# A graph-attention kernel on 8 cores: another order of every engine's work, other PSUM banks, waits and fillers

## The chip, the cores and the metric

The kernel runs on the eight cores of one Trainium2 chip. Each core works on its own two of the sixteen samples; the adjacency matrix and the weights are the same for all, and no core speaks to another. The time is the device time of the slowest core, in microseconds (us); the median of three executions is taken.

## The reference

Cut to what matters (B=16 samples, N=512 nodes, C=128 features, H=256, 8 heads of 16):

```python
r = relu(x @ mlp1_w + b1)                                # 512 x 256
h = r @ W_fc; f1 = h @ a[:256]; f2 = h @ a[256:]
att = softmax(leaky_relu(f1[:, None] + f2[None, :]), axis=2)
r = elu(elu(att @ h)) + r
r = relu(r @ mlp2_w + b2)                                # 512 x 128
h = r @ W_hand                                           # the same, under the mask
att = softmax(where(adj > 0, leaky_relu(f1 + f2), NEG))
r = relu(elu(elu(att @ h)) + r)
x = layernorm(x + r)
q, k, v = split(x @ w_qkv)                               # 8 heads
t = softmax(where(adj > 0, q @ k.T / 4, NEG)) @ v
y = layernorm(x + t) * g1 + be1
y = layernorm(y + relu(y @ w1 + m1) @ w2 + m2) * g2 + be2
x = layernorm(x + y)
```

## The kernel before

A core holds both samples (s = 0, 1) at once. Nodes lie in four tiles of 128; with 128 partitions a sample's `[512, C]` array is one tile of 128 x 512. Each of five engines has a list of steps written out by hand, and runs it strictly in that order; semaphores join the lists. A step is a small function called with (sample, part). The lists are what the change edits.

TensorE (PE). `begin` waits for a zeroed tile and then runs `keep_busy(WARM_UP, ...)`: 128x128x128 bf16 matmuls of zeros, whose result nobody reads. `keep_busy` (L1436) is called twice more before: 8 fillers ahead of the first real matmul, 8 near the end. Then, for each sample: `hidden1` (L1508, x @ mlp1_w), `project1` (L1515, four tiles), `rows_of_f1` (L1521, transposes a maximum), `rows_of_factors1`, `attend1(s, t, half)` (L1535, att @ h for one node tile and one half of the keys), `transpose_gat1`, `hidden2` (L1550), `rows_of_f2` (L1568), `project2` (L1560), `rows_of_terms2`, `attend2` (L1581), `transpose_x1`, `project_qk` (L1602), `project_v` (L1608). `spread_params` (L1445) spreads rows over partitions with matmuls of one row. `bound_products(0..4)` and DVE's `bound_scores(0..4)` work out, beside all this, whether a cheap softmax is safe. The last part is attention over heads: 16 steps a sample of `scores(s, k)` (L1633 adds the mask on TensorE for some, L1635 the product), `attend_heads` (L1648), `transpose_heads`, and the feed-forward part `transpose_y1`, `feed_hidden` (L1666), `feed_out` (L1672), in three parts a sample. `released(...)` is a bare wait, put where a bank must be free.

VectorE (DVE). `prepare_fc` (L909), `prepare_heads` (L930, L932), `relu_out1` (L975), `column_masks` (L943, the mask from the transposed adjacency), `row_masks` (L938), `local_max1` (L980), `arguments1`, `weights1` (L1001, one tile of attention weights), `normalise1` (L1007, L1009), `residual0` (L1014), `row_flags`, `neighbour_max` (L1024), `arguments2` (L1033), `mask_arguments2` (L1104), `normalise2` (L1039, L1043), `mask_scores` (L1201), and, in the tail, `statistics`, `scale_half` (L1157), `weight_half`, `finish_half`, `residual2` (L1220).

ScalarE (ACT) evicts PSUM and takes exponentials: `copy_h1` (L632), `factors1` (L640), `positive1`, `elu_twice1`, `keep_rows` (L730 to L732), `low_branch2` (L671), `exp_att2` (L677), `exp_scores` (L724). GpSimd (POOL) has `finish_gat1` (L462), `mask_arguments2` (L502), `low_part` (L526), `add_bias2` (L537), `stack` (a DMA), `inverse_deviation` (L512, L517), `affine1`. SyncE (SP) issues loads, the stacking DMAs and the stores.

`BANK` gives each PSUM result one of eight banks, so two results in one bank are ordered by the last reader of the first. Before, `R2_rows` of sample 0 shares bank 4 with `gat1_2` of sample 1, which is why TensorE's list has this:

```python
rows_of_terms2(0, 1)
rows_of_terms2(0, 0)
released("low2_ready", 0, 4, 4)
attend1(1, 2, 0)
```

Of the kernel before, what the change touches and what calls it, by code (L numbers as in the profile page):

```python
# [65 lines left out]
    ("a_hand", 0): 7,  # L66
# [5 lines left out]
WARM_UP = 32  # L72
# [16 lines left out]
def gnn_kernel(nc, x, x_cols, adj_rows, adj_cols, mlp1_wc, mlp2_w, W_fc, W_hand, w_qkv, w1, w2, row_params, out):  # L89
# [4 lines left out]
    with ExitStack() as ctx:  # L94
# [58 lines left out]
        out2 = each("out2", [P, N])  # L153
# [178 lines left out]
        def _(sp):  # L332
# [61 lines left out]
            load_weights()  # L394
            load_x(0)
            stack(0, 1, 0)
            load_x(1)
            stack(0, 0, 0)
            load_range()
            stack(0, 1, 1)  # L400
# [18 lines left out]
        def _(pool):  # L419
# [157 lines left out]
            stack(1, 1, 1)  # L577
            stack(1, 0, 2)
# [3 lines left out]
            add_bias2(1)  # L582
            residual1(0, 1)
            residual1(0, 2)
            affine1(0, 0, 1)
            inverse_deviation(0, 1, 1)
            inverse_deviation(0, 2, 0)
            affine1(0, 1, 0)
            inverse_deviation(0, 1, 2)
            affine1(0, 1, 1)  # L590
            affine1(0, 2, 0)
            affine1(0, 2, 1)
            inverse_deviation(0, 2, 1)
            inverse_deviation(1, 1, 0)
            inverse_deviation(0, 3, 0)
# [6 lines left out]
            affine1(1, 1, 0)  # L602
            affine1(1, 1, 1)
            affine1(1, 2, 0)
            inverse_deviation(1, 2, 0)
            affine1(1, 2, 1)
            inverse_deviation(0, 3, 2)
            inverse_deviation(1, 2, 1)
            inverse_deviation(1, 2, 2)
            inverse_deviation(1, 3, 0)  # L610
# [1335 lines left out]
```

## Time and profile before

| | before |
|---|---|
| device time, median of 3 (lowest, highest) | 145.58 us (145.41, 145.61) |
| the profiled execution's own time | 145.4 us |
| its span, slowest core (core 1) | 143.6 us |
| its spans, all cores | 138.9 to 143.6 us |
| busy on core 1: PE, DVE, ACT, POOL | 116.9, 107.9, 77.3, 56.0 us |

The span runs from a core's first instruction to its last. The granted clock is that of TensorE: 1.00 stands for 2.4 GHz, 0.50 for 1.2 GHz. The eight cores run the same program, so two of them side by side are an experiment in themselves: where their clocks differ, so does their time. Line numbers are those of the kernel before.

### The profile page before, as it was taken

To read this page: it belongs to the slowest core of one execution; us is meant where nothing else is said; L and a number is where in the kernel's file an instruction comes from. 1 tells how busy PE (TensorE), PEld (TensorE's weight loads), DVE (VectorE), ACT (ScalarE), POOL (GpSimd) and SP (SyncE) were. 2 spreads that over 40 slices of the span, in tenths; PEclk is the share of its full clock that TensorE was granted. 3 is DMA by queue.
4 is the path that set the end of the run, shared out by engine and by line. 5 is a ranking of instruction groups with operands and counts; after the bars stand their busy time and mean duration, and the time that the engine had idled before them with its cause. 6 is when DMAs were issued, how large, how long until landed. Compare 5 with 4: busy or idle time off the path is not lost.

```text
span 143.6 us, 2556 instructions; the slowest of 8 cores (138.9 to 143.6 us)
## 1 busy us (share of the span) xinstructions
PE 116.9 (81%) x861; PEld 80.7 (56%) x861; DVE 107.9 (75%) x299; ACT 77.3 (54%) x138; POOL 56.0 (39%) x102
## 2 busy tenths in 40 slices
PE   7998989989994997564549889999999999985400
PEld 7556758875673892332439755557554758543200
DVE  0068591698899669795992578899989789888883
ACT  3123411580229775342852698987979898832300
POOL 7992000030006330347870004031225555498983
PEclk9999996999997799999995999999999999999955
DMA  4999300000000000004651000059100000000002
GB/s 130 249 294 283 105 0 5 0 2 0 0 0 0 5 2 0 0 0 116 189 157 56 0 2 7 0 168 252 25 0 5 0 0 0 5 4 32 18 2 91
DMA packets 6080, 7.92 MB, mean 55 GB/s; under 512 B 689, under 2 KB 5169, under 8 KB 5810
## 3 DMA queue, kind: packets, MB, share of 16 engines
q1 hardware_dynamic: 5458, 6.82, 17.0%
q0 software_dynamic: 192, 0.52, 1.4%
q10 hardware_dynamic: 416, 0.40, 1.1%
q8 instruction: 7, 0.11, 0.3%
q14 instruction: 7, 0.06, 0.1%
HBM read 4.07 MB, written 0.52 MB: 32 GB/s over the span
## 4 chain that ended last, share of the span: by engine, by line
PE 47%; DVE 22%; ACT 10%; issue 8%; DMA 6%; POOL 4%; SPq 1%; POOLq 1%; DVEq 0%; ACTq 0%
PE side L1648 6%; PE sc L1635 6%; DMA probs<-in_adj_cols_dram 6%; DVE probs L1201 5%; PE side L1535 5%; PE side L1581 5%; PE sc L1633 3%; PE side L1464 3%; PE sc L1535 3%; DVE low L1024 3%; PE side L1550 3%; ACT low L671 2%; PE side L1515 2%; ACT probs L724 2%; DVE low L1104 2%
## 5 line engine op out<-in xcount | busy, mean ns | idle before, releaser
L1635 PE MATMUL sc<-Qs,Ks 99*128 99x256 bf16 x128 | 23.4, 274 | 0.2
L1201 DVE TENSOR_TENSOR probs<-sc,neg_heads 128x1024 f32<-128x1024 f32 x18 | 21.3, 1219 | 1.4 <-PE sc L1635 1.4
L724 ACT ACTIVATE probs<-probs 128x1024 f32<-128x1024 f32 x18 | 18.8, 1054 | 3.0 <-DVE probs L1201 2.8
L1648 PE MATMUL side<-probs,v 128*32 128x256 f32 x224 | 15.0, 385 | 0.1
L724 ACT ACTIVATE probs<-sc 128x1024 f32<-128x1024 f32 x14 | 14.3, 1030 | 0.6 <-PE sc L1635 0.6
L1635 PEld LDWEIGHTS sc<-Qs,Ks 99*128 99x128 bf16 x128 | 11.3, 98 | 5.7 <-ACT probs L724 1.6
L1633 PE MATMUL sc<-neg_heads,ident_bf 128*128 128x256 bf16 x56 | 13.2, 274 | 1.2 <-ACT probs L724 1.1
L517 POOL TENSOR_TENSOR rstd<-var,minus_half 128x1 f32<-128x1 f32 (+2 forms) x20 | 13.5, 676 | 1.6
L512 POOL TENSOR_SCALAR var<-mv 128x1 f32<-128x1 f32 (+2 forms) x20 | 4.9, 247 | 23.5 <-DVE mv L1150 23.5
L1535 PE MATMUL side<-h,att 128*128 128x257 f32 x40 | 11.9, 439 | 2.1 <-ACT low L671 2.1
L462 POOL TENSOR_TENSOR pos<-pos,neg 128x512 f32<-128x512 f32 x3 | 3.8, 1269 | 22.3 <-ACT neg L656 22.3
L1535 PEld LDWEIGHTS side<-h,att 128*128 128x128 f32 x40 | 8.7, 229 | 3.8 <-ACT low L671 2.3
L1581 PE MATMUL side<-h,att 128*128 128x129 f32 x48 | 8.2, 332 | 2.3 <-ACT att L677 1.7
L502 POOL TENSOR_TENSOR low<-low,neg_T 128x512 f32<-128x512 f32 x4 | 4.5, 1157 | 13.5 <-DVE low L1033 13.5
L1648 PEld LDWEIGHTS side<-probs,v 128*32 128x32 f32 x224 | 5.9, 109 | 5.8 <-issue 2.2
L1581 PEld LDWEIGHTS side<-h,att 128*128 128x128 f32 x48 | 7.4, 239 | 3.0 <-ACT att L677 2.4
L1633 PEld LDWEIGHTS sc<-neg_heads,ident_bf 128*128 128x128 bf16 x56 | 5.6, 100 | 4.2 <-ACT probs L724 2.3
L1515 PE MATMUL side<-Wfc,out 128*128 128x258 f32 x28 | 6.8, 383 | 0.6 <-DVE out L975 0.6
L1535 PE MATMUL sc<-h,att 128*128 128x257 f32 x24 | 7.2, 444 | 0.0
L1150 DVE BATCH_NORM_AGGREGATE mv<-stat 128x2 f32<-128x6 f32 x32 | 4.7, 172 | 3.2
L1515 PEld LDWEIGHTS side<-Wfc,out 128*128 128x128 f32 x28 | 5.2, 190 | 2.0 <-ACT h L632 0.9
L909 DVE CUSTOM_DVE_ANT_0 probs<-sc,Wfc 128x256 f32<-128x256 f32 x4 | 1.7, 424 | 6.1 <-DMA Wfc<-in_L_gnn_W_fc_dram 6.0
(239 smaller groups left out, 266.3 us busy)
## 6 DMA issues: line engine op xcount, KB each, us to landing
Ks<-att SPq DMA_DIRECT2D x10, 128.0 KB, 2.4
Qs<-att SPq DMA_DIRECT2D x10, 128.0 KB, 3.2
probs<-in_adj_cols_dram SPq DMA_DIRECT2D x1, 1024.0 KB, 8.6
probs<-in_adj_rows_dram SPq DMA_DIRECT2D x1, 1024.0 KB, 11.6
xT<-in_x_cols_dram SPq DMA_DIRECT2D x2, 256.0 KB, 4.5
x_nat<-in_x_dram SPq DMA_DIRECT2D x2, 256.0 KB, 6.5
Wfc<-in_L_gnn_W_fc_dram ACTq DMA_DIRECT2D x1, 256.0 KB, 5.7
Qs<-att POOLq DMA_DIRECT2D x2, 128.0 KB, 3.0
```

The costliest lines, as they stand in the source:

```text
L502: nc.gpsimd.tensor_tensor(low[s][:, j, :], low[s][:, j, :], neg_T[:, j, :], ALU.add).then_inc(S[f"argm2_{j // 2}_ready"][s], 1)
L512: nc.gpsimd.tensor_scalar(var[i][s][:, t], mv[i][s][:, t, 1], EPS, None, ALU.add).then_inc(made, 1)
L517: nc.gpsimd.tensor_tensor(rstd[i][s][:, t], var[i][s][:, t], minus_half[:, t], ALU.pow).then_inc(made, 1)
L724: nc.scalar.activation(probs[:, u % 2, e, :], src, ACT.Exp, scale=SCALE).then_inc(S["probs_ready"][s], 1)
L1150: nc.vector.bn_aggr(mv[i][s][:, t, :], stat[i][s][:, t, :]).then_inc(S[step][s], 1)
L1201: nc.vector.tensor_tensor(probs[:, u % 2, e, :].rearrange("p (j i) -> p j i", i=HN), keys_of(sc[k % 2][:, :, :]), neg_heads[:, :, h * HN:( ...
L1515: last = nc.tensor.matmul(side(f"h1_{t}", s)[:, 0:2 + H], out1[s][:, k, t * P:(t + 1) * P], Wfc[:, k, :], start=(k == 0), stop=(k == HC - 1))
L1535: last = nc.tensor.matmul(side(f"gat1_{t}", s)[:, 0:H + 1], att[s][:, j, t * P:(t + 1) * P], h1[s][:, j, 2:], start=(j == 0), stop=(j == T ...
L1581: last = nc.tensor.matmul(side(f"gat2_{i}", s)[:, k * (C + 1):(k + 1) * (C + 1)], att[s][:, j, t * P:(t + 1) * P], h2[s][:, j, 2:], start= ...
L1633: nc.tensor.matmul(dst[:, j, :], ident_bf[:, :], neg_heads[:, j, queries], start=True, stop=False)
L1635: last = nc.tensor.matmul(dst[:, j, :], Ks[s][:, g * GH + e, j * P:(j + 1) * P], Qs[s][:, g * GH + e, queries], start=not on_tensor(s, k), ...
L1648: last = nc.tensor.matmul(side(f"acc_{u}", s)[e * STRIP:(e + 1) * STRIP, 0:HN], v[s][:, j, g, e, :], probs[:, u % 2, e, j * HN:(j + 1) * H ...
```

## The change

No arithmetic is changed; the instructions of all engines are the same but for the fillers. What changes:

- `BANK` is new for nearly every name. `R2_rows` of sample 0 is in bank 5, `gat1_2` of sample 1 in bank 3.
- `WARM_UP` goes from 32 to 46. The 8 fillers behind it and the 8 near the end go. Three groups of 6 come: ahead of `rows_of_f2(0)`, ahead of `transpose_gat1(1, 0, 0)`, and ahead of `transpose_x1(0, 0)`, each behind a wait of its own.
- The lists are reordered. SP loads x of sample 1 together with that of sample 0, at the start.

The diff, cut to its core (BANK and single swaps left out):

```diff
-WARM_UP = 32
+WARM_UP = 46
...
 # SP
+            load_x(1)
             load_x(0)
             stack(0, 1, 0)
-            load_x(1)
...
 # GpSimd
             row_terms2(1)
-            low_part(0, 0)
             mask_arguments2(1, 0)
             mask_arguments2(1, 1)
-            add_bias2(0)
+            low_part(0, 0)
             stack(0, 0, 2)
             inverse_deviation(1, 0, 0)
+            add_bias2(0)
...
 # ScalarE
             copy_h1(1, 1)
             copy_h1(1, 2)
+            keep_rows()
             copy_h1(1, 3)
+            positive1(0, 0)
             factors1(1)
-            positive1(0, 0)
-            keep_rows()
...
             exp_att2(0, 2)
+            elu_twice1(1, 0, 1)
             exp_att2(0, 3)
-            elu_twice1(1, 0, 1)
...
 # VectorE
             prepare_fc()
+            prepare_heads()
             relu_out1(1, 0)
-            column_masks()
             relu_out1(1, 1)
             local_max1(0)
             arguments1(0)
             clamp1(0)
-            prepare_heads()
             weights1(0, 0)
             weights1(0, 1)
             weights1(0, 2)
             weights1(0, 3)
+            column_masks()
             local_max1(1)
             row_masks()
...
+            finish_gat1(0, 1)
             bound_scores(0)
-            finish_gat1(0, 1)
             residual0(0, 0)
             residual0(0, 1)
             weights1(1, 2)
+            row_flags()
             weights1(1, 3)
-            row_flags()
...
             scale_half(1, 1, 0)
-            scale_half(0, 3, 0)
+            scale_half(0, 3, 1)
...
+            finish_half(1, 0)
             residual2(1, 1)
-            scale_half(0, 3, 1)
...
 # TensorE
             begin()
-            keep_busy(8, side("h1_2", 0))
...
             hidden1(0, 1)
+            released("out1_ready", 0, 2, 1)
             hidden1(1, 0)
             hidden1(1, 1)
             project1(0, 0)
+            released("out1_ready", 1, 2, 1)
...
-            released("h1_copied", 1, 4, 4)
+            released("h1_copied", 1, 4, 3)
             spread_params()
+            attend1(0, 2, 0)
+            pe.wait_ge(rows_kept, 1)
+            attend1(0, 0, 0)
+            attend1(0, 0, 1)
+            rows_of_f1(1)
             attend1(0, 1, 0)
...
+            released("att1_ready", 1, 4, 4)
+            pe.wait_ge(row_flags_set, 1)
+            keep_busy(6, side("R2_rows", 0))
+            rows_of_f2(0)
+            project2(0, 0)
+            attend1(1, 0, 0)
             bound_products(1)
...
             rows_of_terms2(0, 1)
             rows_of_terms2(0, 0)
-            released("low2_ready", 0, 4, 4)
             attend1(1, 2, 0)
+            bound_products(2)
+            transpose_out2(0)
+            attend1(1, 3, 0)
             attend1(1, 2, 1)
             attend1(1, 3, 1)
...
             attend2(0, 1, 1)
+            released("pos2_ready", 0, 4, 2)
+            keep_busy(6, side("occupied", 0))
+            transpose_gat1(1, 0, 0)
+            transpose_gat1(1, 0, 1)
             transpose_gat1(1, 1, 0)
...
             pe.wait_ge(occupied_kept, 1)
+            released("sum2_ready", 0, 2, 2)
+            keep_busy(6, side("bound_4", 0))
             transpose_x1(0, 0)
...
             feed_out(1, 0)
-            released("attn_ready", 1, 4, 4)
-            released("rzh_ready", 1, 4, 4)
-            keep_busy(8, side("ff_2", 1))
             transpose_y1(1, 1)
```

## Rows read from the trace of the kernel before

**Rows 1.** The page: its head, and the clock granted in 40 equal slices.

```profile
span 143.6 us, 2556 instructions; the slowest of 8 cores (138.9 to 143.6 us)
PEclk9999996999997799999995999999999999999955
```

**Rows 2.** The view of all cores: span and mean granted clock of each.

```profile
core 1: 143.6 us, clock 0.941
...
core 3: 142.3 us, clock 0.942
core 4: 139.1 us, clock 0.949
core 5: 141.9 us, clock 0.953
```

**Rows 3.** Windows, core 1: length, then busy of PE, PEld, DVE, ACT, POOL, clock, DMA.

```profile
20.00:24.00 4.00, 4.00 (x14) 3.08 (x13) 2.11 (x7) 0.68 (x3) 0.00 (x0) 0.61 0.02 4
...
76.00:80.00 4.00, 4.00 (x25) 3.97 (x24) 0.80 (x4) 1.44 (x4) 0.00 (x0) 0.63 0.12 33
```

**Rows 4.** The same windows view, core 4.

```profile
60.00:63.80 3.80, 3.50 (x4) 0.88 (x4) 2.51 (x5) 1.00 (x3) 3.55 (x8) 0.55 0.00 0
```

**Rows 5.** Timeline, core 5: start, length, engine, line, operation, count, idle before; the first part.

```profile
4.38 1.06 PE L1436 MATMUL side<-warm_bf 128*128 128x128 bf16 x8
...
10.14 4.69 PE L1515 MATMUL side<-Wfc,out 128*128 128x258 f32 x20
...
10.81 2.11 DVE L943 TENSOR_SCALAR neg_T<-probs 128x2048 bf16<-128x2048 int32 x1 [0.50 <-DMA probs<-in_adj_cols_dram]
...
12.84 0.73 DVE L975 TENSOR_SCALAR out<-sc,W 128x512 f32<-128x512 f32 x1
...
17.38 2.96 DVE L1001 TENSOR_SCALAR att<-side,fac 128x512 f32<-128x512 f32 x4 [0.27 <-PE side L1464]
...
18.60 1.77 PE L1445 MATMUL side<-probs,ones_row 1*128 1x512 f32 x6 [0.46 <-ACT h L632]
...
32.06 0.68 DVE L1014 SCALAR_TENSOR_TENSOR out<-sc,out 128x512 f32<-128x512 f32 x1
```

**Rows 6.** Timeline, core 1: the second fillers, and the end of the first residual.

```profile
4.13 0.61 PE L1436 MATMUL side<-warm_bf 128*128 128x128 bf16 x8
...
33.74 0.68 DVE L1014 SCALAR_TENSOR_TENSOR out<-sc,out 128x512 f32<-128x512 f32 x1
```

**Rows 7.** Timeline, core 5, by engine: from the second layer to the end of attend2.

```profile
43.40 4.40 PE L1535 MATMUL side<-h,att 128*128 128x257 f32 x12 [2.08 <-ACT low L671]
...
44.37 1.61 DVE L1104 TENSOR_TENSOR low<-low,neg_T 128x512 f32<-128x512 f32 x2
...
53.84 0.69 DVE L1014 SCALAR_TENSOR_TENSOR out<-side,out 128x512 f32<-128x512 f32 x1
...
70.05 2.68 DVE L1104 TENSOR_TENSOR low<-low,neg_T 128x512 f32<-128x512 f32 x2
...
78.30 0.17 DVE L1039 RECIPROCAL rz<-side 128x2 f32<-128x2 f32 x1 [1.81 <-PE side L1581]
...
66.73 1.15 POOL L526 TENSOR_TENSOR att<-low,att 128x512 bf16<-128x512 f32 x1 [0.93 <-DVE att L1191]
...
70.47 1.72 POOL L537 TENSOR_TENSOR x_nat<-x,rows_b 128x512 f32<-128x512 f32 x1
```

**Rows 8.** Timeline, core 4: the same two DVE lines as in rows 7.

```profile
52.36 0.68 DVE L1014 SCALAR_TENSOR_TENSOR out<-side,out 128x512 f32<-128x512 f32 x1
...
75.34 0.17 DVE L1039 RECIPROCAL rz<-side 128x2 f32<-128x2 f32 x1 [0.97 <-PE side L1581]
```

**Rows 9.** Windows, core 5: the stage of head attention (columns as in rows 3).

```profile
84.00:126.00 42.00, 41.42 (x451) 25.02 (x449) 37.47 (x84) 35.36 (x51) 16.42 (x34) 1.00 0.15 39
```

**Rows 10.** Timeline, core 1, the tail: the last fillers, and scale_half(0, 3, 1).

```profile
130.74 0.61 PE L1436 MATMUL side<-warm_bf 128*128 128x128 bf16 x8
...
132.32 0.31 DVE L1157 TENSOR_SCALAR y1n<-attn,mv,rstd 128x128 f32<-128x128 f32 x1
```

More of the change, by code:

```diff
@@ L394, in _ @@
             load_weights()
+            load_x(1)
             load_x(0)
             stack(0, 1, 0)
-            load_x(1)
             stack(0, 0, 0)
+            stack(0, 1, 1)
             load_range()
-            stack(0, 1, 1)
             stack(0, 0, 1)
@@ L581, in _ @@
             affine1(0, 0, 0)
-            add_bias2(1)
+            affine1(0, 0, 1)
             residual1(0, 1)
+            inverse_deviation(0, 1, 1)
             residual1(0, 2)
-            affine1(0, 0, 1)
-            inverse_deviation(0, 1, 1)
+            inverse_deviation(0, 1, 2)
             inverse_deviation(0, 2, 0)
             affine1(0, 1, 0)
-            inverse_deviation(0, 1, 2)
             affine1(0, 1, 1)
             affine1(0, 2, 0)
+            inverse_deviation(0, 3, 0)
             affine1(0, 2, 1)
@@ L790, in _ @@
             low_branch2(0, 3)
-            elu_twice1(1, 0, 0)
             positive1(1, 0)
             positive1(1, 1)
+            elu_twice1(1, 0, 0)
             exp_att2(0, 0)
@@ L1283, in _ @@
             weights1(1, 2)
+            row_flags()
             weights1(1, 3)
-            row_flags()
             unmask_empty_rows()
-            bound_scores(1)
             neighbour_max(0, 0)
@@ L1292, in _ @@
             normalise1(1, 1)
+            bound_scores(1)
             arguments2(0, 0)
@@ L1302, in _ @@
             normalise2(0, 0)
+            finish_gat2(0, 0, 0)
             normalise2(0, 1)
-            finish_gat2(0, 0, 0)
             residual0(1, 0)
+            residual0(1, 1)
             finish_gat2(0, 1, 0)
-            residual0(1, 1)
             finish_gat2(0, 0, 1)
@@ L1347, in _ @@
             mask_scores(0, 7)
+            query_cols(1)
             mask_scores(0, 8)
-            query_cols(1)
-            normalise_heads(0, 0)
             rest(1, 1)
             middle_part(1, 1)
-            low_part(1, 1)
             rest(1, 0)
@@ L1356, in _ @@
             low_part(1, 0)
+            low_part(1, 1)
             mask_scores(0, 11)
@@ L1423, in _ @@
             statistics(1, 3, 1)
+            scale_half(0, 3, 2)
             finish_half(1, 2)
-            scale_half(0, 3, 2)
             statistics(1, 3, 2)
@@ L1721, in _ @@
             rows_of_factors1(0)
-            released("h1_copied", 1, 4, 1)
+            released("h1_copied", 1, 4, 2)
             project1(1, 3)
-            released("h1_copied", 1, 4, 4)
+            released("h1_copied", 1, 4, 3)
             spread_params()
+            attend1(0, 2, 0)
[3 more added lines that the diff above has]
+            rows_of_f1(1)
             attend1(0, 1, 0)
-            rows_of_f1(1)
-            attend1(0, 0, 0)
-            attend1(0, 2, 0)
-            attend1(0, 0, 1)
             attend1(0, 1, 1)
+            released("fmax1_ready", 1, 1, 1)
+            attend1(0, 3, 0)
             attend1(0, 2, 1)
-            released("pos1_ready", 0, 4, 1)
-            attend1(0, 3, 0)
             attend1(0, 3, 1)
@@ L1737, in _ @@
             rows_of_factors1(1)
-            count_rows()
-            bound_products(0)
-            released("pos1_ready", 0, 4, 4)
-            transpose_gat1(0, 1, 0)
-            transpose_gat1(0, 0, 0)
-            attend1(1, 0, 0)
-            transpose_gat1(0, 0, 1)
-            transpose_gat1(0, 1, 1)
-            attend1(1, 3, 0)
+            released("pos1_ready", 0, 4, 4)
+            transpose_gat1(0, 0, 0)
+            bound_products(0)
+            attend1(1, 1, 0)
+            transpose_gat1(0, 0, 1)
+            pe.wait_ge(bound_step, 1)
+            transpose_gat1(0, 1, 0)
+            transpose_gat1(0, 1, 1)
+            count_rows()
             hidden2(0, 0)
             hidden2(0, 1)
-            bound_products(1)
-            rows_of_f2(0)
-            released("att1_ready", 1, 4, 4)
-            project2(0, 0)
-            pe.wait_ge(bound_step, 2)
-            transpose_out2(0)
+            released("att1_ready", 1, 4, 4)
[4 more added lines that the diff above has]
+            attend1(1, 0, 0)
+            bound_products(1)
+            project2(0, 1)
             attend1(1, 0, 1)
-            released("h2_copied", 0, 2, 1)
-            project2(0, 1)
-            attend1(1, 1, 0)
             attend1(1, 1, 1)
@@ L1789, in _ @@
             project2(1, 1)
+            bound_products(3)
             project_qk(0, 1)
[L1791 removed]
             project_qk(0, 0)
+            bound_products(4)
+            rows_of_terms2(1, 1)
             released("high_ready", 0, 2, 1)
             released("rest_ready", 0, 2, 1)
[L1795 to L1798 removed]
             rows_of_terms2(1, 0)
```

131 lines of the change are left out of this document (61 added, 70 removed), and 32 rows, old and new, of the table BANK.

## The prediction, made before the changed kernel was run

> **What bounds the kernel now.** I read the view of all cores first. All cores run one program on like data, yet their spans go from 138.9 to 143.6 us [rows 1, 2]. The page's line of the granted clock says why: core 1's TensorE falls to 1.2 GHz three times before the tail [rows 1]. In the windows these are 20 to 24 us (mean grant 0.61) and 76 to 80 us (0.63) [rows 3]; the one between, near 45 us, shows in slices 13 and 14 of the page. Core 5 lacks the first and ends 1.7 us earlier; core 4 has a single fall, at 60 us (0.55) [rows 4], and ends 2.8 us earlier still [rows 2]. So the metric, the slowest of eight, is set by where the clock falls.
>
> The timelines price each fall, as everything else on the cores is alike. First fall: the second residual0 of sample 0 starts at 33.74 on core 1 and 32.06 on core 5 [rows 5, 6]: 1.68 us. Second: the last residual0 of sample 1 starts at 53.84 on core 5, at 52.36 on core 4 [rows 7, 8]: 1.48. Third: from there to the last L1039 it is 24.46 us on core 5 and 22.98 on core 4: 1.48 net. The fall at 60 us on core 4 lies inside that stretch, where TensorE mostly waits, and costs little. What TensorE did before the falls: before the first it ran `spread_params` (matmuls of one row, 1.77 us) behind 0.46 us of idleness [rows 5]; before the second it stood idle 2.08 us ahead of twelve attend1 matmuls, for the eviction of `R2_rows` [rows 7], because of the shared bank 4.
>
> Between 84 and 126 us TensorE is busy 41.4 of 42.0 us [rows 9]: that stage is bound by its instructions. The tail is a chain of small VectorE and GpSimd steps.
>
> **The change, part by part.** The sum is made against the profiled execution, 145.4 us for a span of 143.6; 1.8 lie around the span, and it stands 0.2 below the median of 145.58.
>
> *Second fall.* `R2_rows` moves to bank 5, so the three attend1 halves no longer wait, and `attend1(1, 3, 0)`, `bound_products(2)` and `transpose_out2(0)` are put into the hole. TensorE should run through, and the clock should stay: -1.48. The halves themselves end earlier by the 2.08 too, but their reader comes late instead: VectorE has arguments2 and two masks (1.61 us) to do first [rows 7], and ScalarE now takes `elu_twice1(1, 0, 1)` ahead of the last exponential. So nothing beyond the clock is gained. `row_flags` goes ahead of `weights1(1, 3)`, and the first filler group waits for both, ahead of `rows_of_f2(0)`, on which neighbour_max waits: six fillers at 0.61/8 [rows 6] are 0.46, of which some 0.1 to 0.3 was cover. With `bound_scores(1)` put ahead of arguments2 (0.1) I take +0.3 (bounds 0 and 0.8). Together -1.2.
>
> *Front.* Warm-up plus fillers were 32 + 8 = 40, now 46. The eight take 1.06 us on core 5 and 0.61 on core 1 [rows 5, 6], so six more cost 0.46 to 0.8; as the clock rises while they run, less real work is left at 1.2 GHz, and I take +0.3. What covered it: before, `relu_out1(1, 1)` (12.84) stood behind `column_masks` (10.81, 2.11 us) on every core, which gave project1 slack on core 1 and little on core 5, where twenty matmuls run without a gap from 10.14 to 14.83 [rows 5]. That queue is gone, which is worth up to 0.4 to a core like core 1. But the 2.11 us now stand behind weights1(0, 3), which ended at 20.34 [rows 5], ahead of local_max1(1), row_masks and arguments1(1). `rows_of_f1(1)` stands in TensorE's list in front of five attend1 halves and waits for local_max1(1): an estimate from these rows is 0.3 of idle TensorE, and VectorE then reaches normalise1 and weights1(1, 0) that much later. Front: +0.6 (bounds -0.4 and +1.2); on core 3, the latest of the two-fall cores [rows 2], I take +1.0.
>
> *First fall.* `spread_params` now follows project1(1, 3) after `h1_copied` 3 of 4, not 4 of 4, so the 0.46 ahead of it goes, and attend1 no longer waits behind it. I take it that no core falls there any more: the slowest is then a core with two falls before, not core 1.
>
> *Masks of sample 1.* Two mask_arguments2 take 1.61 us in sample 0 and 2.68 in sample 1, where GpSimd runs `add_bias2` (1.72) beside them [rows 7]. Now `low_part(0, 0)` (1.15) [rows 7] stands there, and add_bias2 comes after the stack DMA. In proportion (1.07 x 0.57/1.72) that is 0.36 off the path into attend2; bounds 0 and 1.07. I take -0.4. The stack issued behind it starts no later than before, since 1.15 has taken the place of 1.72. By the Trainium skill, page SBUF — State Buffer, section Who interferes with whom, a VectorE instruction with two SBUF inputs and a GpSimd one that reads SBUF exclude each other for the whole instruction; by that rule the gain would be all of 1.72 - 1.15 = 0.57, and the trace's 2.68 against 1.61 agrees with it in kind.
>
> *Fillers two and three, third fall.* Ahead of `transpose_gat1(1, 0, 0)` and `transpose_x1(0, 0)` TensorE waits anyway: 0 (up to 0.4 each if the waits end last). Between 60 and 73 us the list is nearly the old one, so one fall stays somewhere there, and on some core it will hit attend2: 0.
>
> *Head attention.* The same matmuls in slightly other order, at 41.4 busy of 42.0: 0, bounds -0.7 and +1.5.
>
> *Tail.* `scale_half(0, 3, 1)` (0.31 us) [rows 10] leaves the stretch in which VectorE is the chain: -0.25. The eight fillers that go (0.61) [rows 10] ran while TensorE waited for VectorE: 0. x of sample 1 is loaded early, behind the adjacency; if it slows that, column_masks and row_masks stand late enough now to cover it.
>
> *Sum.* Core 3: 142.3 + 1.0 - 1.2 - 0.4 - 0.25 = 141.45 us of span; core 5: 141.9 + 0.6 - 1.85 = 140.65; core 1, which loses its first fall and has -0.4 in front, 143.6 - 1.68 - 0.4 - 1.85 = 139.7. With the 1.8 around it the slowest is 143.2 us, 1.6% less than 145.58.
>
> **The rivals.**
> 1. *The third fall goes too*, by the fillers or because no core's clock meets attend2: 1.48 less, 141.7. For it: core 4 misses it now [rows 4, 8]. Against it: cores 1 and 5 do not [rows 3, 7], and eight cores must all miss it.
> 2. *The second fall stays.* TensorE still has 1 to 2 us without work ahead of the last exponential of sample 0. Then the 1.48 is not gained: 144.7.
> 3. *The phase rival.* In which phase the clock starts differs from core to core. The first fall then comes back on one like core 1: 139.7 + 1.7 = 141.4 there, and on one like core 3 it gives 143.1 + 1.8 = 144.9. By the Trainium skill, TensorE: Matmul & The Clock Gate, section What's actually happening, the number of slow matmuls at the start varies with that phase and should not be fitted to; by this rule the six more are pure delay.
> 4. *Slower: VectorE's new order starves attend1.* The 2.11 us of column_masks and the 1.22 us of row_masks hold arguments1(1). If TensorE's wait at `rows_of_f1(1)` and at `fmax1_ready` passes some 1 us, the clock falls in the attend1 halves on all cores: 1.7 and another 0.9 of stall: 143.2 + 2.6 = 145.8, and more with a loss in head attention.
> 5. *Slower: a wait in head attention.* TensorE runs in order; a transpose moved ahead of its input costs its wait each time. Three of 0.8 us and up make 145.6 and more.
>
> **How the numbers follow.** Forecast 143.2 (own range 142.3 to 144.3): 0.45. Rival 1: 0.10. Rival 2: 0.12. Rival 3: 0.10, of which half meets further losses and ends near no change. Rival 4: 0.13; rival 5: 0.10. Faster than 145.29: 0.45 + 0.10 + 0.12 + 0.05 and a little of rival 5, 0.74. Within 0.2%, about what a measurement of this kernel can tell from no change: 0.08. Slower: 0.18. The range for 8 in 10 reaches from rival 1 with some of the masks' bound, 141.4, to rival 4, 146.1.
>
> **What would show it.** Right: no core's clock below 1.00 between 40 and 50 us and near 21 us; the three attend1 halves without an idle time for L671; the second residual0 of sample 0 near 32.7 on most cores; the two L1104 of sample 1 near 2.2; one fall a core between 60 and 80. Wrong: an idle time of 1 us or more at `rows_of_f1(1)`, a fall before 30 us on several cores, an 84-to-126 stage that is over 1 us longer, or a slowest core that still shows three falls.

## The result, and the profile after

The changed kernel takes 146.34 us (median of five runs, 146.19 to 146.42) against 145.58: a ratio of 1.0054, 95% interval 1.0038 to 1.007. It is 0.5% slower: a small difference, but clear of the noise. The forecast was 143.2 and faster; the time lies 0.24 us above the top of the range. Ratios and their intervals rest on the executions in which no group of cores ran in the chip's slower state; medians are over all executions.

The view of all cores, then the head and the clock's line of the page (core 0, the slowest), against [rows 1, 2]:

```profile
core 0: 144.5 us, clock 0.944
core 1: 141.0 us, clock 0.940
core 2: 142.3 us, clock 0.965
core 3: 142.9 us, clock 0.942
```

```profile
span 144.5 us, 2585 instructions; the slowest of 8 cores (140.5 to 144.5 us)
...
PEclk9999999999999999999968999999999999997555
```

One dip is left ahead of the tail, where core 1 had three [rows 1]. The windows of core 0 (length, then busy of PE, PEld, DVE, ACT, POOL, clock, DMA share, GB/s) say the same of the places that [rows 3] showed:

```profile
20.00:24.00 4.00, 4.00 (x18) 3.03 (x18) 4.00 (x6) 1.31 (x4) 0.00 (x0) 1.00 0.01 4
42.00:46.00 4.00, 4.00 (x26) 3.68 (x25) 3.93 (x8) 3.92 (x8) 2.28 (x2) 1.00 0.00 0
73.00:77.00 4.00, 3.86 (x20) 3.86 (x21) 0.81 (x4) 0.94 (x4) 0.00 (x0) 0.58 0.37 108
```

No core falls to 1.2 GHz before 60 us any more. The only fall before the tail that still costs is the one inside attend2 (73.6 us), and of the eight cores only core 0 has it: from its last L677 to its last L1039 are 5.53 us, on the other seven 3.89. So what the change was forecast to do to the clock, it did, and the time still rose. The starts of like instructions on the two cores say where (core 5 before, the core of [rows 5, 7]; core 0 after):

| stretch, from start to start | before | after | difference |
|---|---|---|---|
| 0 to the first L1535 (attend1) | 20.30 | 21.46 | +1.16 |
| to the last L661 (relu_out2 of sample 1) | 35.51 | 34.21 | -1.30 |
| to the last L677 (last exponential of sample 1) | 16.96 | 16.79 | -0.17 |
| to the last L1039 (end of attend2), both with a fall | 5.53 | 5.53 | 0 |
| to the last L740 (end of head attention) | 47.52 | 48.95 | +1.43 |
| to the last L1157 (end of the tail) | 13.71 | 15.17 | +1.46 |
| sum | 139.53 | 142.11 | +2.58 |

That is the difference of the spans, 144.5 - 141.9. The metric rose by less, since the slowest core before was core 1, with one fall more. Three places lose: front, head attention, tail. These are the rows behind them. Timeline of core 0, VectorE and GpSimd, in front:

```profile
9.65 0.38 DVE L930 TENSOR_REDUCE probs<-ident 128x8 f32<-128x128 f32 x1
10.07 1.84 DVE L932 COPY probs<-probs 128x128 f32<-128x128 f32 x1
11.95 0.75 DVE L975 TENSOR_SCALAR out<-side,W 128x512 f32<-128x512 f32 x1
...
10.03 1.80 POOL L449 MEMSET Ks<- 3x2048 f32 x1
...
12.76 3.75 PE L1515 MATMUL side<-Wfc,out 128*128 128x258 f32 x16 [1.36 <-DVE out L975]
```

`prepare_heads` (L930, L932) was moved from behind clamp1(0) to behind `prepare_fc`, ahead of the first relu_out1. Its copy of 128x128 takes 1.84 us there, beside GpSimd's memset of the shift rows (10.03 to 11.83), and TensorE waits 1.36 us for relu_out1. Before, core 5 (first fence), and core 1 of the changed kernel (second), which got to the copy ahead of that memset, beside the end of the one before it (8.17 to 9.97):

```profile
16.87 0.23 DVE L932 COPY probs<-probs 128x128 f32<-128x128 f32 x1
```

```profile
9.74 0.32 DVE L932 COPY probs<-probs 128x128 f32<-128x128 f32 x1
```

The eight cores part into two groups: the first weights1 (L1001) starts at 18.99 on cores 0, 2, 3 and 6, and at 17.13 to 17.26 on 1, 4, 5 and 7. The late group holds the slowest core. Timeline of core 3, head attention:

```profile
91.30 2.74 DVE L1109 TENSOR_TENSOR att<-low,att 128x512 bf16<-128x512 f32 x2
93.96 4.69 DVE L1201 TENSOR_TENSOR probs<-sc,neg_heads 128x1024 f32<-128x1024 f32 x4
...
91.59 1.29 POOL L537 TENSOR_TENSOR x_nat<-x,rows_b 128x512 f32<-128x512 f32 x1
...
95.23 0.61 PE L1635 MATMUL sc<-Qs,Ks 99*128 99x256 bf16 x4 [1.23 <-DVE probs L1201]
```

The two `low_part` of sample 1 (L1109) take 2.74 us: the first alone takes 2.13, with `add_bias2(1)` (L537) inside its time, and the second 0.68. Core 5 of before has 0.69 for each, with no GpSimd arithmetic near. (That add_bias2(1) moved is one of the single swaps that the diff above leaves out, and so is ScalarE's exchange in the tail, below.) The next mask of scores is late, and TensorE waits 1.23. Timeline of core 0, the tail:

```profile
127.71 0.35 DVE L1157 TENSOR_SCALAR y1n<-attn,mv,rstd 128x128 f32<-128x128 f32 x1 [0.46 <-POOL rstd L517]
...
128.97 0.62 DVE L1163 TENSOR_TENSOR attn<-attn,x 128x128 f32<-128x128 f32 x1
...
128.72 0.72 POOL L555 TENSOR_TENSOR y1n<-y1n,rows_b 128x256 f32<-128x256 f32 x1
...
133.82 0.46 ACT L754 ACTIVATE y1T<-sc,W 128x128 f32<-128x128 f32 x1 [1.10 <-PE sc L1464]
134.18 0.36 ACT L759 ACTIVATE y1T<-sc,W 128x128 f32<-128x128 f32 x1
...
134.59 0.80 PE L1672 MATMUL sc<-M,y1T 128*128 128x128 f32 x2 [0.81 <-ACT y1T L759]
```

`scale_half(0, 3, 1)` (the L1157) now stands ahead of normalise_heads(1, 2) and waits 0.46 us for its deviation from GpSimd. ScalarE does copy_y1T(1, 2) (the L754) ahead of relu_hid(1, 1) (the L759) and waits 1.10 for the transpose, with TensorE waiting behind it.

### The profile page after: what moved, and what is told of

Same layout as the page of the kernel before. It is cut to its first block, busy times and chain, and to the rows that moved or that the text cites. A ratio compares the mean times of both kernels' runs of the same rounds, so it can differ in the third digit from the quotient of the medians.

```text
span 144.5 us, 2585 instructions; the slowest of 8 cores (140.5 to 144.5 us)
## 1 busy us (share of the span) xinstructions
PE 117.2 (81%) x877; PEld 81.4 (56%) x877; DVE 110.5 (76%) x299; ACT 77.6 (54%) x138; POOL 56.1 (39%) x102
## 4 chain that ended last, share of the span: by engine, by line
PE 34%; DVE 33%; issue 13%; ACT 10%; POOL 6%; POOLq 1%; DVEq 0%; ACTq 0%
PE side L1515 4%; DVE probs L1201 4%; ACT probs L724 4%; PE side L1535 4%; PE sc L1635 4%; PE side L1648 3%; PE side L1581 3%; PE sc L1436 3%; DVE low L1104 3%; DVE low L1024 3%; POOL rstd L517 2%; PE side L1464 2%; DVE stat L1146 2%; DVE low L1033 2%; PE sc L1550 1%
## 5 line engine op out<-in xcount | busy, mean ns | idle before, releaser
L1201 DVE TENSOR_TENSOR probs<-sc,neg_heads 128x1024 f32<-128x1024 f32 x18 | 21.4, 1217 | 1.3 <-PE sc L1635 0.7
L724 ACT ACTIVATE probs<-probs 128x1024 f32<-128x1024 f32 x18 | 18.6, 1054 | 3.7 <-DVE probs L1201 3.5
L724 ACT ACTIVATE probs<-sc 128x1024 f32<-128x1024 f32 x14 | 14.1, 1026 | 0.8 <-PE sc L1635 0.8
L1581 PE MATMUL side<-h,att 128*128 128x129 f32 x64 | 10.6, 321 | 2.8 <-ACT att L677 2.3
L1581 PEld LDWEIGHTS side<-h,att 128*128 128x128 f32 x64 | 9.4, 226 | 4.0 <-ACT att L677 3.3
L1535 PE MATMUL side<-h,att 128*128 128x257 f32 x40 | 9.5, 384 | 0.1
L1535 PEld LDWEIGHTS side<-h,att 128*128 128x128 f32 x40 | 7.3, 190 | 1.4 <-issue 0.3
L1436 PE MATMUL sc<-warm_bf 128*128 128x128 bf16 x58 | 5.8, 286 | 1.8 <-DVE warm_bf L901 1.0
L909 DVE CUSTOM_DVE_ANT_0 probs<-sc,Wfc 128x256 f32<-128x256 f32 x4 | 1.7, 424 | 6.8 <-PE sc L1445 6.7
L1001 DVE TENSOR_SCALAR att<-side,fac 128x512 f32<-128x512 f32 x8 | 6.1, 803 | 0.8 <-PE side L1464 0.7
```

The costliest lines, as they stand in the source:

```text
L724: nc.scalar.activation(probs[:, u % 2, e, :], src, ACT.Exp, scale=SCALE).then_inc(S["probs_ready"][s], 1)
L1001: nc.vector.tensor_scalar(att[s][:, j, :], side("R_rows", s), fac1[s][:, j, 1:2], fac1[s][:, j, 2:3], ALU.mult, ALU.max).then_inc(S["att1_ ...
L1201: nc.vector.tensor_tensor(probs[:, u % 2, e, :].rearrange("p (j i) -> p j i", i=HN), keys_of(sc[k % 2][:, :, :]), neg_heads[:, :, h * HN:( ...
L1436: nc.tensor.matmul(dst[:, 0:P], warm_bf[:, :], warm_bf[:, :], start=True, stop=True)
L1535: last = nc.tensor.matmul(side(f"gat1_{t}", s)[:, 0:H + 1], att[s][:, j, t * P:(t + 1) * P], h1[s][:, j, 2:], start=(j == 0), stop=(j == T ...
L1581: last = nc.tensor.matmul(side(f"gat2_{i}", s)[:, k * (C + 1):(k + 1) * (C + 1)], att[s][:, j, t * P:(t + 1) * P], h2[s][:, j, 2:], start= ...
```

## The experiments

Each is an edit of the changed kernel unless said otherwise, and computes the whole of the reference. "Front" is the first L1001, "stage" the time from the first L724 to the last L740 (47.3 after, 46.35 before), "tail" the time from the last L740 to the last L1157 (15.17 and 13.71; 14.6 on cores 2 and 5 of the changed kernel). Where a run has no ratio, the kernel was executed once; such a run is read by the landmarks that its cores share, and its time is only the slowest core of one execution.

### The front

**heads_back**: `prepare_heads` in its old place.

```
-            prepare_heads()
             ...
             clamp1(0)
+            prepare_heads()
```

> The changed kernel with prepare_heads() put back behind clamp1(0) on VectorE; nothing else. Theory A (the copy L932 waits for GpSimd's 1.80 us memset L449 of the shift rows, which began at 10.03 us, on the cores whose L932 comes after it): L932 takes 0.2 to 0.4 us on all eight cores, no core's first weights1 (L1001) starts after 17.4 us, the 1.86 us between the two groups of cores is gone, and the time falls by about 1.5 to 1.9 us from 146.3 to 144.4 to 144.8, as the slowest is then a core whose clock falls in attend2 alone. Rival B (the front is late on some cores because the longer warm-up ends there at 1.2 GHz): the groups stay 1.8 us apart and the time within 0.3 us of 146.3.

Measured: 144.31 us, ratio to the kernel before 0.9913 (0.9887 to 0.9939). The copy takes 0.23 us on all eight cores. The slowest front is core 6:

```profile
17.69 0.23 DVE L932 COPY probs<-probs 128x128 f32<-128x128 f32 x1
18.19 1.53 DVE L1001 TENSOR_SCALAR att<-side,fac 128x512 f32<-128x512 f32 x2 [0.28 <-PE side L1464]
```

So the one moved pair is worth 2.0 us of the metric, in two parts. Core 6, the slowest here, starts attend1 0.87 earlier than the late cores of the changed kernel (20.59 against 21.46); a fall at 64.9 us takes 0.4 of that back ahead of the last L671. And no core has a fall inside attend2 any more, which was worth 1.65 on core 0. That every front would come to 17.4 missed: they go from 17.09 to 18.19. With the copy out of the way attend1 starts at 19.48 to 20.59 over the cores, where it started at 20.30 to 20.59 before.

**memset_late**: the move stays; the last of the four memsets waits instead.

```
                     for n, (dst, value) in enumerate(((Qs[s], 0.0), (Ks[s], ONE_TWICE))):
+                        if s == 1 and n == 1:
+                            pool.wait_ge(S["h1_copied"][0], count("h1_copied", 0, T, 1))
                         nc.gpsimd.memset(dst[KP:KS, :, :].bitcast(F32), value).then_inc(rows_set, 1)
```

> The changed kernel; on GpSimd the last of the four memsets of the shift rows waits for the first copy_h1 of sample 0, so that it does not run while VectorE makes same_head; prepare_heads() stays where the change puts it. Theory A (the memset holds up the copy): L932 takes 0.2 to 0.4 us on every core and the first L1001 starts near 17.1 to 17.5 us on all. Rival C (it is the place of prepare_heads among VectorE's steps that costs, not the memset): some cores still start L1001 near 19.0.

Measured: 145.0 us. Timeline of core 0 (its lines stand two lower in the file):

```profile
10.74 0.23 DVE L934 COPY probs<-probs 128x128 f32<-128x128 f32 x1
...
12.59 1.80 POOL L451 MEMSET Ks<- 3x2048 f32 x1 [2.60 <-ACT h L634]
```

The copy stands where the change put it, and takes 0.23 on six cores once the memset has gone from beside it; on cores 3 and 5 it starts at 9.65 and 9.64, beside the memset before (8.18 to 9.97), and takes 0.41 to 0.42. The move is harmless by itself; the collision is the cause. That every front would lie between 17.1 and 17.5 missed: what is left of the spread, 18.04 on core 0 against 17.14 on cores 3 and 5, comes with a later first hidden matmul (5.76 against 5.14). The stage is 47.8 us in this run, 0.5 longer than in the changed kernel; why is open.

**warm40**: heads_back with the old warm-up.

```
-WARM_UP = 46
+WARM_UP = 32
...
+            keep_busy(8, side("h1_2", 0))
```

> The kernel of heads_back with WARM_UP of 32 and the 8 fillers behind begin() again. Theory N (the six more fillers are pure delay where the clock is still low): the first L1508 starts near 5.2 instead of 5.3 to 5.9, and the first L1001, from 17.1 to 18.2 over the cores in heads_back, comes 0.2 to 0.5 us earlier on the late ones. Rival O (they bring the clock up ahead of the first real matmuls and cost nothing): L1001 starts within 0.1 of heads_back's on the late cores.

Measured: 145.45 us. On seven cores the front is 16.86 to 17.68, where heads_back has 17.09 to 18.19: 0.2 less at the early end and 0.5 at the late one, about the price that the prediction gave to the longer warm-up. Core 7 starts its first hidden matmul only at 6.40 (the others by 5.12), as it waits for the load of the first weights, and has a fall inside attend2 (72.2 us) too; it sets the time.

**b_heads_fwd**: the kernel before, with only `prepare_heads` moved forward.

```
+            prepare_heads()
             ...
             clamp1(0)
-            prepare_heads()
```

> The kernel before with prepare_heads() moved to directly behind prepare_fc() on VectorE, the one step that the change put beside GpSimd's memsets. Theory A: on every core whose L932 begins after the last memset L449 has begun (10.03 us), it takes 1.3 to 1.9 us instead of 0.23; relu_out1(1, 0), column_masks and relu_out1(1, 1) queue behind it and the first L1001 comes 1 to 2 us later than 17.38 there; on the others 0.2 to 0.6. Time 146.5 to 147.5. Rival B: L932 takes 0.2 to 0.4 us everywhere, time within 0.5 us of 145.6.

Measured: 145.47 us beside 145.60 for the kernel before. The collision is there on every core:

```profile
10.12 1.81 DVE L932 COPY probs<-probs 128x128 f32<-128x128 f32 x1
```

The copies take 0.57 to 1.81 us and the front is 18.23 on six cores (17.38 before), 0.85 later. The two short ones, on cores 3 and 5, start beside the memset before (8.18 to 9.97) and end just behind it: core 5's starts at 9.07 and takes 0.99. But the later start moves the work against the clock: cores 0, 2 and 7, with a front of 18.23, have a single fall before the tail (67.5 us), and end at 139.7 to 139.9. Cores 1, 4 and 6, with the same front and falls near 44.5 and 75, end at 142.9 to 143.2; cores 3 and 5, with three falls, at 143.6. The cost of a late front and the set of falls mix in the slowest core, so one run of the metric doesn't show the 0.85 (the time expected was 146.5 to 147.5, and missed); the landmarks do.

### The middle

**wait_back**: the old wait ahead of the twelve attend1 matmuls.

```
+            released("low2_ready", 0, 4, 4)
             attend1(1, 2, 0)
```

> The changed kernel with the old bare wait of TensorE on all four low_branch2 of sample 0 put ahead of attend1(1, 2, 0), where the shared bank had asked for it. Theory J (this wait is what made the clock fall near 44 us): TensorE stands idle for about 2 us, the clock falls between 41 and 48 us on five or more cores, and there relu_out2 of sample 1 (the last L661) comes 1 to 2 us later after that of sample 0 than the 20.2 of the changed kernel. Rival K (the six fillers and the other order keep the clock up without the bank): no fall before 60 us and a delay below 0.5 us.

Measured: 147.94 us, and the same idle time as in [rows 7] (core 3):

```profile
44.58 1.13 PE L1535 MATMUL sc<-h,att 128*128 128x257 f32 x4 [2.08 <-ACT low L671]
```

The fall came back on three cores only (0, 1 and 7, at 42.4 to 44.4), where five were expected. From the first to the last L661 the changed kernel takes 20.2 us, core 3 here 21.4 with no fall, core 1 here 22.9 with one: the wait costs 1.15 by itself and the fall 1.56 more. So 2 us of idleness don't bring a fall on every core. The kernel before says the same: all its cores have this wait (2.07 to 2.08), six fall there, and cores 4 and 7 do not. These two take 34.01 and 34.00 us from attend1 to the last L661, the changed kernel without the wait 34.21. So in the old order the wait cost nothing by itself; in the new one it costs 1.15.

**nofill3**: the three groups of six fillers taken out.

```
-            keep_busy(6, side("R2_rows", 0))
...
-            keep_busy(6, side("occupied", 0))
...
-            keep_busy(6, side("bound_4", 0))
```

> The changed kernel without its three groups of six fillers. Theory L (they do nothing for the clock; the bank and the order keep it up): no core's clock falls before 60 us, the falls between 60 and 78 us are as before, and from the first L661 to the first L1024 the first group's 0.1 to 0.3 us is gained. Rival M (they hold the clock): falls appear near 44 or 55 us on at least three cores.

Measured: 146.55 us, and no fall before 60 us on any core: these fillers don't hold the clock. Nor do they cost: without the first group the matmul behind it starts later, here core 2 (core 0 of the changed kernel: 36.19).

```profile
36.39 1.10 PE L1568 MATMUL side<-out,Wh 128*128 128x512 f32 x2 [0.97 <-ACT out L661]
```

L1024 starts 37.70 against 37.54 behind it. The prediction's 0.1 to 0.3 for that group has the wrong sign; the size is small.

### Head attention

**hybrid**: from head attention on, the lists of VectorE, ScalarE and TensorE and the banks of the kernel before, and GpSimd's list from stack(1, 1, 1) on; three places of the edit, of some sixty lines.

```
-            add_bias2(1)
             stack(1, 0, 2)
             ...
+            add_bias2(1)
...
-            scale_half(0, 3, 1)
             normalise_heads(1, 2)
...
-            released("oT_ready", 0, 4, 2)
-            transpose_heads(0, 0)
-            project_v(1)
...
```

> The changed kernel up to attend2 of sample 1, and from the first head scores on the lists and the banks of the kernel before (BANK of acc, oT, y1T, hid, ff; GpSimd from stack(1, 1, 1) on). Theory D (the new order of head attention and tail costs 0.9 and 0.9 to 1.4 us): from the first exponential of the scores (L724) to the last oT copy (L740) 46.4 us instead of 47.3, from there to the last L1157 13.7 to 13.8 instead of 14.6 to 15.2, time about 144.0. Rival E (both stages are longer because of what the front leaves them, the clock's phase or the early load of x, not because of their own order): 47.3 and 15 stay, time 146.3.

Measured: 143.62 us, ratio 0.9881 (0.9863 to 0.99), stage 45.9 to 46.6, tail 13.70 to 13.72 on seven cores and 13.96 on core 0. That places 2.7 us of loss behind attend2, and no nearer. The next run does.

**bias_back**: one pair of GpSimd's steps exchanged.

```
-            add_bias2(1)
             stack(1, 0, 2)
+            add_bias2(1)
```

> The changed kernel with one pair of GpSimd's steps exchanged: add_bias2(1) stands behind stack(1, 0, 2) again. In the changed kernel the head attention takes 47.3 us from the first exponential of scores to the last copy of a head's output on the cores looked at, 46.35 before. Its trace shows one hole in TensorE's work that the kernel before has not: 1.23 us ahead of scores of sample 0, ended by VectorE's mask of scores; ahead of that mask stand the two low parts of the stack, 2.74 us for both, where the kernel before has 0.69 for each, and GpSimd's add_bias2(1) (1.29 us) lies beside them. Theory K (this collision is the whole loss of the stage): the two low parts take 0.7 each, the hole of 1.2 is gone, the stage takes 46.3 to 46.5 on every core, and the tail stays at 15.2 (14.6 where the clock falls late): some 0.9 less, 145.2 to 145.6 with the usual cores. Rival O (the new order of the lists and the banks costs it, and the hole only shows there): the low parts get short but the stage stays at 47.0 or more; 146.0 to 146.5.

Measured: 143.38 us. Timeline of core 0:

```profile
91.26 1.30 DVE L1109 TENSOR_TENSOR att<-low,att 128x512 bf16<-128x512 f32 x2
92.47 1.22 DVE L1201 TENSOR_TENSOR probs<-sc,neg_heads 128x1024 f32<-128x1024 f32 x1
...
92.80 1.29 POOL L537 TENSOR_TENSOR x_nat<-x,rows_b 128x512 f32<-128x512 f32 x1
...
93.36 1.05 PE L1635 MATMUL sc<-Qs,Ks 99*128 99x256 bf16 x8
```

The two low parts take 1.30, the hole is gone, and the stage is 45.98 to 46.15 on the eight cores. Theory K holds (its stage was to be 46.3 to 46.5, and is shorter still): from the end of attend2 to the last L740 core 0 takes 47.80 us, core 1 47.67, where the changed kernel took 48.95 and the kernel before 47.52. This pair is 1.15 to 1.28 of the 1.43 that the stage lost. The time fell by 3.0, more than expected, because no core of the late front has a fall inside attend2 in this run: core 0 ends attend2 at 76.34, where it ended it at 77.99 in the changed kernel. Of the 3.0, 1.65 is that fall, 1.15 the stage and 0.16 the tail. The 1.65 is luck of this execution as far as the runs tell: on its five late cores the clock first rises to 2.4 GHz at 5.9 to 6.9 us. In the changed kernel, hybrid, nofill3, bias_back, act_swap, scale_back and tail_fill, which share this front and this middle, every late core whose clock rises by 5.8 us has the fall inside attend2, and none whose clock rises at 6.0 or later. What the edit itself is worth is the 1.15 to 1.28.

### The tail

**act_swap**: ScalarE's two steps in their old order.

```
-            copy_y1T(1, 2)
             relu_hid(1, 1)
+            copy_y1T(1, 2)
```

> The changed kernel with relu_hid(1, 1) ahead of copy_y1T(1, 2) on ScalarE again, one swap near the end. Theory F (relu_hid(1, 1) waits behind a copy whose transpose is not there yet; that delays the last two feed-forward parts): from the last L740 to the last L1157 about 0.6 us less on every core, 14.0 to 14.6 instead of 14.6 to 15.2. Rival G (the tail is longer because the fillers ahead of transpose_y1(1, 1) are gone and the clock falls there): unchanged within 0.1.

Measured: 145.81 us; the tail is 14.60 to 14.66 on all cores, 0.5 shorter than the 15.17. On core 0 relu_hid is now ahead of the copy:

```profile
132.02 0.37 ACT L759 ACTIVATE y1T<-sc,W 128x128 f32<-128x128 f32 x1 [0.89 <-PE sc L1666]
132.28 0.45 ACT L754 ACTIVATE y1T<-sc,W 128x128 f32<-128x128 f32 x1
```

**scale_back**: act_swap, and `scale_half(0, 3, 1)` in its old place.

```
             scale_half(1, 1, 0)
-            scale_half(0, 3, 1)
             normalise_heads(1, 2)
             ...
             residual2(1, 1)
+            scale_half(0, 3, 1)
```

> The kernel of act_swap with scale_half(0, 3, 1) put back behind residual2(1, 1) on VectorE. Theory H (ahead of normalise_heads(1, 2) it waits 0.46 us for GpSimd's rstd and then takes 0.34, and so delays the chain of sample 1; my own step of the prediction took this move for a gain of 0.25): from the last L740 to the last L1157 14.6 falls by 0.3 to 0.7 us. Rival I (VectorE has room there and the time goes elsewhere, the move is the gain of 0.25 that was forecast): 14.6 to 14.9.

Measured: 145.34 us, tail 14.12 to 14.17, another 0.5 shorter. The time fell by 0.5 too, on cores that again include late fronts with a fall inside attend2. L1163 on core 0 is back at its old length:

```profile
128.27 0.29 DVE L1211 TENSOR_TENSOR attn<-sc,rzh 128x128 f32<-128x128 f32 x1
128.59 0.29 DVE L1163 TENSOR_TENSOR attn<-attn,x 128x128 f32<-128x128 f32 x1
```

**tail_fill**: the eight tail fillers of the kernel before put back, nothing else.

```
+            released("attn_ready", 1, 4, 4)
+            released("rzh_ready", 1, 4, 4)
+            keep_busy(8, side("oT_2", 1))
             transpose_y1(1, 1)
```

> The changed kernel with the 8 fillers (and their two waits) ahead of transpose_y1(1, 1) again, into bank 4. Theory G (the clock falls during the last feed-forward parts because they are gone, which costs where ScalarE takes the copy ahead of the relu): from the last L740 to the last L1157 15.2 falls to 14.6 on cores whose clock stays up to about 133 us. Rival P (they change nothing): 15.1 to 15.2.

Measured: 146.22 us. Seven of the eight cores have a tail of 14.60 to 14.63, and core 0 one of 15.02. Core 3, whose tail was 15.17, shows why:

```profile
128.59 0.61 PE L1436 MATMUL side<-warm_bf 128*128 128x128 bf16 x8
130.13 0.33 PE L1464 MATMUL sc<-ident,y1n 128*128 128x128 f32 x1 [0.93 <-DVE y1n L1157]
```

Its clock falls at 132.9, not at 129.8. In the changed kernel too the cores with a late last fall (2 at 132.5 and 5 at 130.8, both some 7 us behind their last L740, where core 3 has 4.5) have tails of 14.6. So the 0.5 of ScalarE's order and the 0.5 of the missing fillers are the same half microsecond: while the granted clock is at 1.2 GHz the transpose that ScalarE waits for comes late, and undoing either is enough. On core 0 the last fall still came at 132.2, 5.2 us behind the last L740, and the fillers gave only 0.16 there. So on the core that sets the time it was ScalarE's order that cost.

### All of it

**four_back**: heads_back, bias_back, act_swap and scale_back together; everything else is the change's.

> The changed kernel with its four steps undone to which a cost was traced: prepare_heads() behind clamp1(0), add_bias2(1) behind stack(1, 0, 2), relu_hid(1, 1) ahead of copy_y1T(1, 2), scale_half(0, 3, 1) behind residual2(1, 1). All other steps, banks and fillers are the change's. If the four costs add up: front as in the first of these that was undone (copy of 0.23 us on every core), stage 46.4, tail 14.15: 144.3 - 0.9 - 1.05 = 142.3 us (141.9 to 142.9). If theory O holds: 143.2 or more. The version with the old lists for head attention and tail took 141.8; the 0.4 between is what the rest of the tail's new order then costs (tail 14.15 against 13.7).

Measured: 141.84 us, ratio 0.9728 (0.9679 to 0.9776), just under the range expected: on all eight cores the copy takes 0.23, the stage 45.98 to 46.09 and the tail 14.11 to 14.13.

**best1**: hybrid with prepare_heads() in its old place. **best2**: the same with the old warm-up (the edits of heads_back and warm40).

> The kernel of hybrid with prepare_heads() back behind clamp1(0): the change's middle, the old head attention and tail, no copy beside a memset. Both costs add up if they are separate: hybrid gained 2.4 us on each core, heads_back up to 1.86 on the late ones. Theory: 141.5 to 142.5 us, the first L1001 at 17.1 to 18.2, head stage 46.0 to 46.6, tail 13.7. Rival (with the front even, more cores meet the fall in attend2 and the slowest stays): 143.3 to 143.8.

> The kernel of best1 with WARM_UP 32 and the 8 fillers behind begin() again. By warm40 the late cores start L1001 at most 0.5 us earlier: 0.2 to 0.5 us below best1 if a late core is the slowest, the same if the slowest is one that meets the fall in attend2.

Measured: best1 141.81 us, ratio 0.9757 (0.9714 to 0.98); best2 141.94, ratio 0.9747 (0.9722 to 0.9771), from 141.42, 141.69, 142.19 and one execution of 144.75. That best2 would lie 0.2 to 0.5 below best1 can't be seen: the three can't be told apart, and all beat both kernels by 2% or more. The page of four_back, its head and the line of the clock (core 1, the slowest there):

```profile
span 139.9 us, 2585 instructions; the slowest of 8 cores (138.2 to 139.9 us)
...
PEclk9999999999999999997589999999999999999555
```

## Why the prediction failed, step by step

The forecast for core 5 was a change of -1.25 us (140.65 against 141.9); core 0 of the changed kernel lies 2.6 above core 5 of before. The 3.8 between split by term: tail 1.71, head attention 1.43, front 0.56, masks 0.23, and the second fall gave 0.1 more than forecast. Front and head attention stayed inside the bounds given for them (+1.2 and +1.5); the tail had been given none. So the steps that failed are the two terms taken for nothing or for a gain, in the tail and in head attention, and then the front. (A slip besides: the sum, 143.2, is made against the profiled execution; against the median of 145.58 it would be 143.4.)

**Second fall: right.** Gone on all cores, and the stretch from attend1 to the end of sample 1 is 1.30 shorter where -1.2 was forecast. wait_back prices the parts: a fall is 1.56 (forecast 1.48), and the 2.08 of idleness costs 1.15 by itself in the new order. That it is worth nothing beyond the clock was right for the old order, from which it was read (34.0 on the cores without a fall, 34.21 now).

**First fall: right.** No core falls near 21 us. That isn't the phase of the start: core 1 of before fell there after its clock had first risen at 3.8 us, and cores with the changed front whose clock rises as early don't (core 6 of act_swap and of tail_fill, 3.8; core 3 of nofill3, 3.6). Which of the moved steps did it wasn't tried.

**Third fall: right for the metric.** I let one fall stay that hits attend2 on some core. It does on one core of eight, and that is the slowest. Six cores have theirs near 66 to 68 us, where it costs nothing, and core 2 has none.

**Front: +0.6 became +1.16, by a step that I had not priced.** I forecast +0.6, and +1.0 for the latest core, from the longer warm-up and the move of column_masks. Core 0 is 1.61 later than before at its first L1001 and 1.16 later at attend1. The working never priced the move of `prepare_heads`: it is in the diff, it issues a reduction and a copy, and I took the 0.23 of its old place for free. Its new neighbour on GpSimd makes it 1.84. What I did price was too dear: with prepare_heads back, the latest core starts attend1 at 20.59, as before, and the earliest 0.8 sooner than before. The warm-up costs 0.2 to 0.5 (warm40), against +0.3, but the 0.3 of waiting at `rows_of_f1(1)` never came: TensorE runs without a gap there (24.16 us on core 0). So that the front came out inside its bounds is partly luck.

**Head attention, the second failed step: 0 became +1.43.** The stage counted from the first exponential shows only +0.95, as the two positive2 that now stand together ahead of it start it 0.5 later; hybrid has them too and takes 47.58 to 48.31 from the end of attend2, 0.06 to 0.79 more than before. I bounded this stage by TensorE's busy share and looked only for waits of TensorE's own moves. The loss came from GpSimd's list, two steps away: add_bias2(1) beside low_part, VectorE late, TensorE late. Rival 5 named transposes moved ahead of their inputs; the time agrees with it, the mechanism doesn't.

**Masks: -0.4 became -0.1.** Mask and low_part collide as mask and add_bias2 did. Timeline of core 0:

```profile
69.84 2.58 DVE L1104 TENSOR_TENSOR low<-low,neg_T 128x512 f32<-128x512 f32 x2
...
70.27 1.61 POOL L526 TENSOR_TENSOR att<-low,att 128x512 bf16<-128x512 f32 x1
```

The masks take 2.58 against 2.68 [rows 7], and the GpSimd step itself stretches from 1.15 to 1.61. Both sides give way, so the 1.72 of add_bias2 in [rows 7] was a stretched length too; out of a collision this addition takes 1.29 (bias_back). I set the stretched 1.72 against the 1.15 of a low_part alone. The two neighbours differ by 1.29 - 1.15 = 0.14, and the masks gained 0.10.

By the Trainium skill, page SBUF — State Buffer, section Who interferes with whom, a copy in a two-port mode and a GpSimd instruction shut each other out, and whichever issues first holds the shared ports for its whole length. The front agrees: the memset starts at 10.03 and ends at 11.83, the copy, issued at 10.07, ends at 11.91. On core 7 the copy comes first (9.96, 0.23 us), and the memset takes 1.90 in place of 1.80. In head attention the same section's rule for two SBUF inputs against a GpSimd instruction that reads SBUF makes, as an estimate, 0.69 + 1.29 + 0.69 = 2.67 for both low parts and the GpSimd step, and the trace has 2.74. The order does not agree there: the first low part starts at 91.30, 0.29 ahead of the addition, and is the one that gets longer. I had quoted this section for the masks alone and had not asked it of each moved step.

**Tail, the largest miss: -0.25 became +1.46.** The step "scale_half(0, 3, 1) leaves the stretch in which VectorE is the chain" had the wrong sign: scale_back shows that it costs 0.5 where it went, as it waits 0.46 for GpSimd ahead of the chain, and L1163 then meets GpSimd's add and takes 0.62, not 0.29; how the 0.5 divides between the two isn't shown. The step "the eight fillers that go: 0" cost 0.5 on cores like core 3 (tail_fill) and 0.16 on core 0, by way of ScalarE's exchanged order, which I had not listed. The last 0.4, 14.13 against 13.71, lies in the rest of the tail's new order and banks; which step it is wasn't tried. The last fall of the clock is not it: in scale_back core 5 has it 7.1 us behind its last L740 and the others 4.0 to 5.2 us, and all have a tail of 14.12 to 14.18.

**The chances.** The rivals were looked at from TensorE and its clock alone, and so were the terms of front and head attention. Slower got 0.18 with two mechanisms, and both were TensorE starved by its own order or by a long queue; all four costs found are VectorE or ScalarE put beside or behind the wrong step.

## What to carry to other kernels

When a change reorders several engines at once, list for every moved VectorE step what GpSimd does at that moment in the new order, and price it at the end of that neighbour, not at its old length: one copy of 0.23 us became 1.6 longer, and one addition of 1.29 cost 1.2. And take a length from a place where nothing lies beside it. Removing clock falls is real money (1.5 to 1.7 us each here), but it is read on the slowest of the cores, and a few tenths of start time shuffle which core keeps a fall; so compare by landmarks between stages on several cores, and use the metric only for the sum. A reorder that loses as a whole may still be mostly right: four small steps put back turned +0.5% into -2.7%.

## What the runs showed of the chip that was not expected

- A memset by GpSimd on 3 partitions held a VectorE copy of 128x128 f32 for up to 1.6 us (1.84 against 0.23), while the memset before it (8.17 to 9.97) left VectorE's L909 at its 0.42. That memset holds the copy as well where they meet: on core 5 of b_heads_fwd the copy starts at 9.07 and ends at 10.06, after 0.99 us.
- Two groups of cores 1.86 us apart came out of start times that differ by a few tenths: whether the copy issues just before the last memset (9.74 to 9.96 us on the early cores) or behind its start (10.07 to 10.83 on the late ones) decides.
- Fillers ahead of a matmul whose input isn't there yet let it start 0.17 to 0.2 us sooner (36.19 with them, 36.39 without).
- With the wait of 2.08 us on TensorE put back, the clock fell near it on three cores of eight and on none of the other five, in one and the same run; with the same wait in the kernel before, it fell on six of eight.
